# Squares of the upper channels: summed by a fifth selector matmul instead of a GpSimd addition

### What is the reference?

```python
x = x + conv(_ln_c(x), conv_W)     # x: (128, 128, 56, 56) f32; layer norm over the 128 channels of each pixel;
                                   # conv sums channel c and c + 64 first, then a small banded convolution
t = to_tokens(x)                   # (128, 3136, 128)
t = t + ffn(_ln_t(t), W, V, gamma, beta)
# ffn: Wx = t @ W.T; BatchNorm over ALL images and tokens (mean, var of Wx over batch and time);
#      then a scan over the 3136 tokens: y = sigmoid(wx_t + y @ V.T)
```

### Which lines change?

The addition of the two tiles of squares on GpSimd (VectorE in the first 8 steps) goes, with its semaphore. The upper squares get a second buffer of their own, and TensorE sums them by one more float32 selector matmul into the same strip, rows 64 to 95, behind the other matmuls of the step; it alone now signals that the step is summed. 

```diff
-        sq_up = carve(TN)
+        sq_up = carve(2 * TN).rearrange("p (k t) -> p k t", k=2)
...
-        def join_and_fold(eng, t):
+        def fold(eng, t):
             eng.wait_ge(s_sq, t.n + 1)
-            eng.tensor_tensor(sq_low[:, t.n % 2], sq_low[:, t.n % 2], sq_up, ALU.add).then_inc(s_q, 1)
             low, up = folded[:, t.pair % PLSLOTS], upper[:, t.pair % PUSLOTS].rearrange("p (r w) -> p r w", w=W)
...
                     at_least(act, s_sum0, t.n - 1)
                     act.activation(sq_low[:, t.n % 2].rearrange("p (r w) -> p r w", w=W),
                                    folded[:, t.pair % PLSLOTS, ROWS * t.g + 1:ROWS * (t.g + 1) + 1, :], ACT.Square)
-                    at_least(act, s_q, t.n)
-                    act.activation(sq_up, upper[:, t.pair % PUSLOTS, TN * t.g:TN * (t.g + 1)], ACT.Square).then_inc(s_sq, 1)
+                    act.activation(sq_up[:, t.n % 2], upper[:, t.pair % PUSLOTS, TN * t.g:TN * (t.g + 1)], ACT.Square).then_inc(s_sq, 1)
...
-                if t.live:
-                    pe.wait_ge(s_q, t.n + 1)
...
                     pe.wait_ge(s_fold, t.n + 1)
-                    pe.matmul(bank[64:96, 0:TN], pair_row, sq_low[:, t.n % 2], start=first, stop=last)
+                    pe.matmul(bank[64:96, 0:TN], pair_row, sq_low[:, t.n % 2], start=first, stop=False)
                     pe.matmul(bank[32:64, 0:TN], pair_row,
                               folded[:, t.pair % PLSLOTS, ROWS * g + 1:ROWS * (g + 1) + 1, :].rearrange("p r w -> p (r w)"),
-                              start=first, stop=last and not (t1.live and t1.own)).then_inc(s_sum0, 1)
+                              start=first, stop=last and not (t1.live and t1.own))
...
                     ins.then_inc(s_sum1, 1)
+                if t.live:
+                    pe.matmul(bank[64:96, 0:TN], pair_row, sq_up[:, t.n % 2], start=False, stop=last).then_inc(s_sum0, 1)
```

More of the change, by code:

```diff
@@ L267, in metaformer_layer @@
         s_sq = sem("squares_ready")
-        s_q = sem("squares_joined")
         s_fold = sem("folded_ready")
@@ L502, in tick @@
                         pool.wait_ge(s_fold, FILL)
-                    join_and_fold(pool, t)
+                    fold(pool, t)
                 if n is not None and at == 2:
@@ L774, in tick @@
                 if j < FILL:
-                    join_and_fold(dve, Step(j, 0))
+                    fold(dve, Step(j, 0))
                 if j == PREP_TICK:
```

### Where does the old version spend its time?

How to read it: one execution, slowest core, us unless ns; L and a number is a source line. 1 busy time by engine, 2 the same in 40 slices (tenths; PEclk the granted TensorE clock), 3 DMA queues, 4 the chain that set the end, 5 groups by cost and what they waited for, 6 DMA issues and landing times.

```text
span 2761.6 us, 51572 instructions; the slowest of 8 cores (2743.5 to 2761.6 us)
## 1 busy us (share of the span) xinstructions
PE 2529.8 (92%) x18284; PEld 1067.0 (39%) x18284; DVE 2382.2 (86%) x3492; ACT 1971.0 (71%) x3856; POOL 2196.2 (80%) x1657
## 2 busy tenths in 40 slices
PE   5999999999999999999999999999999999799996
PEld 1333333333333333333333333333333333366664
DVE  4677789999999999999999899998999999788885
ACT  4666667777777777777777777777777776466664
POOL 5677788988988889898898899998999886453444
PEclk9999999999999999999999999999999999899998
DMA  8988776666776666667666666666667652405522
GB/s 204 277 230 239 240 213 175 173 183 187 187 187 188 187 186 180 168 180 187 180 179 182 180 185 177 186 183 179 186 187 187 187 154 91 172 1 188 188 94 95
DMA packets 75017, 492.35 MB, mean 178 GB/s; under 512 B 9820, under 2 KB 11008, under 8 KB 60672
## 3 DMA queue, kind: packets, MB, share of 16 engines
q1 hardware_dynamic: 74760, 488.99, 63.8%
HBM read 437.27 MB, written 51.69 MB: 177 GB/s over the span
## 4 chain that ended last, share of the span: by engine, by line
POOL 57%; PE 24%; issue 15%; DVE 2%; DMA 1%; ACT 0%; POOLq 0%; SPq 0%; DVEq 0%; ACTq 0%
POOL arena L513 20%; POOL arena L341 15%; POOL arena L338 15%; PE banks L1066 6%; PE banks L928 4%; PE banks L1050 3%; PE banks L976 3%; POOL arena L518 2%; POOL arena L507 2%; POOL rstd L497 2%; PE banks L943 2%; PE banks L962 2%; PE banks L1021 2%; PE banks L915 1%; DMA band_dram<-arena 1%
## 5 line engine op out<-in xcount | busy, mean ns | idle before, releaser
L513 POOL TENSOR_TENSOR arena<-arena 128x896 f16<-128x896 f32 x448 | 857.0, 1913 | 36.3 <-ACT arena L615 36.0
L928 PE MATMUL banks<-arena,cw_all 64*128 64x448 f16 x7056 | 748.4, 354 | 50.7 <-DVE arena L747 50.7
L338 POOL TENSOR_TENSOR arena<-arena 128x448 f32<-128x448 f32 x440 | 501.5, 1140 | 287.5 <-ACT arena L589 282.5
L567 ACT ACTIVATE arena<-arena 128x896 f32<-128x896 f32 x448 | 425.3, 949 | 295.9 <-DVE arena L747 216.8
L764 DVE BATCH_NORM_STATS2 arena<-banks 128x6 f32<-128x448 f32 x896 | 517.7, 617 | 3.2 <-PE banks L943 1.9
L747 DVE TENSOR_TENSOR arena<-arena,banks 128x896 f32<-128x896 f32 x448 | 480.1, 1072 | 44.8 <-PE banks L928 26.4
L943 PE MATMUL banks<-arena,wc_h 128*128 128x448 f16 x1792 | 503.2, 363 | 2.9 <-POOL arena L513 2.0
L341 POOL TENSOR_TENSOR arena<-arena 128x448 f32<-128x448 f32 x440 | 501.0, 1139 | 0.0
L928 PEld LDWEIGHTS banks<-arena,cw_all 64*128 64x128 f16 x7056 | 321.1, 95 | 461.3 <-ACT arena L561 114.1
L755 DVE TENSOR_TENSOR arena<-arena,banks 128x896 f32<-128x896 f32 x448 | 483.3, 1079 | 7.9 <-PE banks L915 4.5
L962 PE MATMUL banks<-arena,sel_pair 128*32 128x448 f32 x896 | 429.1, 562 | 25.7 <-DVE arena L341 17.6
(11 more groups left out here) (128 smaller groups left out, 3289.5 us busy)
## 6 DMA issues: line engine op xcount, KB each, us to landing
arena<-x SPq DMA_DIRECT2D x64, 1792.0 KB, 8.7
arena<-x SPq DMA_DIRECT2D x124, 784.0 KB, 12.9
arena<-x SPq DMA_DIRECT2D x64, 1344.0 KB, 13.4
arena<-x SPq DMA_DIRECT2D x132, 448.0 KB, 11.0
arena<-x SPq DMA_DIRECT2D x124, 336.0 KB, 13.4
x_dram<-arena SPq DMA_DIRECT2D x8, 3136.0 KB, 19.6
arena<-x_dram SPq DMA_DIRECT2D x4, 6272.0 KB, 21.2
out_x<-arena SPq DMA_DIRECT2D x4, 6272.0 KB, 19.3
```

What stands on the lines that cost most here:

```text
L338: eng.tensor_tensor(sq_low[:, t.n % 2], sq_low[:, t.n % 2], sq_up, ALU.add).then_inc(s_q, 1)
L513: pool.tensor_tensor(ul[:, t.n % 3], xs[:, t.pair % XSLOTS, :, TN * t.g:TN * (t.g + 1)], uh[:, t.n % 3], ALU.subtract).then_inc(s_ul, 1)
L567: act.activation(x1sq[:, t.n % 2], xs[:, t.pair % XSLOTS, :, TN * t.g:TN * (t.g + 1)], ACT.Square).then_inc(s_sq1, 1)
L928: return pe.matmul(dst, w[half, tap, :], xhl[half, t.n % XHSLOTS, a, :, tap:tap + width], start=first, stop=last)
```

### How long did it take before?

| | before |
|---|---|
| median of 3 runs | 2765.17 us |
| profiled execution: its own time, and its span (slowest core) | 2763.74 us, 2761.6 us |
| spans of the eight cores | 2743.5 to 2761.6 us |
| busy share: PE, DVE, ACT, POOL | 92%, 86%, 71%, 80% |
| chain that ended last | POOL 57%, PE 24%, issue 15% |
| the GpSimd addition of squares (L338) | 440 times 1140 ns, 501.5 us busy |
| the fold behind it (L341) | 440 times 1139 ns, 501.0 us busy |

### What was expected?

It took TensorE, the fullest engine, to bound the kernel: 358 us for the fifth matmul, less 152 us of waits, leaves 206 us, less 16 us for the clock; 2765 + 190 = 2955 us, range 2910 to 3015.

### Faster or slower?

New time over old: 1.0501, so slower.

The changed kernel takes 2900.65 us (median of 4 runs, 2899.98 to 2903.33) against 2765.05 us for the kernel before beside it (4 runs): a ratio of 1.0501, 95% interval 1.0485 to 1.0516, so 135.6 us slower. The forecast had the direction right and the size too high: 2955 us, with a range of 2910 to 3015 us whose lower end lies 9 us above the measured time.

A forecast was written before the change was run, and what follows sets the result against it.

The forecast's parts named there:

- TensorE is the engine that bounds these steps, and the kernel gets slower: Steps of other images: TensorE is fullest, busy 1651.43 of 1800 us; chance of slower 0.93.
- 0.80 us for each of all 448 steps, 358 us: Sums of every step: the fifth matmul queues in the first sum's strip, costing 0.80 us times 448, 358 us.
- a matmul waits only for its own strip: TensorE's sums: four in different strips run side by side in about 0.8 us; one whose strip is taken queues behind.
- Both waits of TensorE go, 152 us: Once per pair of other images: TensorE's waits for 1/std and VectorE's convolution addition vanish, saving about 152 us.
- The lighter GpSimd and the longer steps together remove the wait for 1/std: Steps of other images: lighter GpSimd plus longer ticks remove TensorE's wait for GpSimd, 98.1 us in 51 waits.
- 16 us for the clock: TensorE in steps of other images: when full, its granted clock is 1.00 against 0.98, taking off 16 us.

### Why was the prediction right in direction and wrong in size?

The main cause of the slowdown is the fifth matmul. In each of the 392 steps of other images it finds its strip of 32 output rows already taken by the first of the four sums and stands alone behind them for 0.73 us, on TensorE, which bounds those steps. That is 392 x 0.73 = 286 us. Taking the matmul out of the changed kernel, so that the squares of the upper channels enter no sum, brought it from 2900.65 to 2702.6 us. That is 198 us and not 286 us, since TensorE then waits 1.66 us per pair for VectorE and 0.53 us for 1/std in place of 0.93 us for VectorE alone, 71 us over 56 pairs; the other 17 us stay open. It is the strip that makes the price and not the number of matmuls: a sixth one in another strip ran beside the fifth, the sums took 1.63 us against 1.62 us, and eight cores had spans of 2897.8 to 2903.0 us against 2893.0 to 2901.6 us with five. The Trainium skill, "TensorEngine Tiling (Array Packing)", section "Tiling Modes", says that different tiles of the array can load weights and multiply in parallel; the trace agrees, with four sums in 0.89 us and the fifth alone 0.73 us.

The balance of the measured 135.6 us, over the 56 pairs of other images: the fifth matmul +286 us; the wait for 1/std, 1.92 us per pair before and none after, -108 us; the clock, by which TensorE's work without the fifth went from 4.64 to 4.56 us per step (as measured in the kernel with neither addition nor fifth matmul, whose clock was 1.00 in this part), -32 us; the wait for VectorE, 0.91 and 0.93 us per pair, +1 us. That is +147 us, and the 11 us by which it is too much stay open.

The forecast step by step:

- TensorE is the engine that bounds these steps, and the kernel gets slower: right. Its share of the chain that ended last went from 24% to 77%, and GpSimd's from 57% to 1%.
- 0.80 us for each of all 448 steps, 358 us: wrong, this term was mis-sized by 72 us, the largest miss. In the 56 steps of own images the fifth matmul costs nothing: there two other matmuls already queue in another strip, the fifth runs beside one of them, and the sums took 2.38 us before and after. The argument that a matmul waits only for its own strip was the forecast's own, but it was not applied to the steps from which the price was read. That is 45 us. In the other steps the price is 0.73 us and not 0.80 us, another 27 us. The forecast halved the time from the start of the two extra matmuls of an own step to the next work, 1.60 us; but the sums took 2.38 us in a step with these two and 0.89 us in one without, 1.49 us for both.
- Both waits of TensorE go, 152 us: half wrong. The wait for GpSimd's last operation on 1/std went. The one for VectorE's addition of the convolution stayed at 0.93 us per pair, 52 us over 56 pairs, because VectorE's clamp of the variance, right ahead of that addition on the same engine, grew from 0.95 to 1.70 us and ate the 0.73 us that the longer step gave. GpSimd, relieved of its addition of squares, started its 1.89 us subtraction just ahead of the clamp, and the clamp ended 0.24 to 0.25 us after it. With that subtraction held back until the clamp was done, the clamp took 0.43 us, the wait was gone and the kernel took 2844.3 us, 56 us less. The Trainium skill, "SBUF — State Buffer", section "SBUF: two separate sides", describes the port pair that VectorE and GpSimd share as an exclusive lock: when a VectorE instruction needs the pair, as in a 2-port performance mode, the first comer holds it for its whole instruction. The clamp's three durations (0.43, 0.95 and 1.70 us) agree with that; that the clamp ran in such a mode no run here shows.
- The lighter GpSimd and the longer steps together remove the wait for 1/std: the longer steps alone were enough. With GpSimd's addition put back beside the fifth matmul that wait was still absent. So what GpSimd gave up bought nothing once TensorE had the matmul; it cost some 37 us, since the kernel with the addition put back took 2863.9 us (one run). GpSimd's relief is worth something only without the matmul, where the kernel took 2702.6 us and that wait was 0.53 us per pair.
- 16 us for the clock: too small, about 32 us. The forecast gave no working for its 16 us; from 0.98 to 1.00 on TensorE's 1651.43 busy us would have been some 33 us. Before, the waits of 1.9 us for 1/std were followed in 17 of 51 pairs by a stretch at 1.2 GHz, 58 us in all, in which two matmuls of the projection took 0.95 us instead of 0.54 us. With those waits gone the clock was 1.00 from 400 to 2200 us. In the kernel with neither addition nor fifth matmul TensorE still waited up to 1.7 us at a time there, and its clock was 1.00 too.

Together: the forecast charged 72 us too much for the matmul and took 16 us too little off for the clock, but took 45 us too much off for the waits (152 us against 108 - 1 = 107 us). That is 43 us of the 54 us by which it was too high, and the rest is the 11 us left open above. The misses have opposite signs, so that it came within 54 us is in part luck.

### What carries over to other kernels?

Work moved to the fullest engine is paid there wherever it can't run beside what that engine already does. A wait that a relieved engine would shorten can also go because the step gets longer: price the two separately and then look whether they remove the same wait. For matmuls that write strips, count how many fall to the fullest strip, in each kind of step on its own, since here one more in a strip that wasn't the fullest was free. When an engine gets lighter, look which of its instructions will now run beside others' work: here its next one moved onto a VectorE instruction that ended only after it.

### What did the hardware show that was not expected?

A VectorE tensor_scalar on 64x448 float32, the clamp of the variance, took 0.43 us with no GpSimd instruction running when it began, 0.95 us with one of 1.13 us and 1.70 us with one of 1.89 us; it ended 0.24 to 0.25 us behind that one in every pair between 400 and 2200 us. With an addition put back on GpSimd whose result nobody reads the kernel took 2863.9 us, and without it 2900.65 us, because GpSimd's instructions then fell differently against that clamp. And in the records of own steps a matmul issued behind two others of another strip began with the first of them, at 305.33 us against 305.32 us, and so ahead of the second, at 306.07 us.
